# One two-bank PSUM tile and one copy for the transposed exponentials of a graph attention

### What does this kernel compute?

```python
def gat_layer(x, graph, W, b):
    h = x @ W
    s = jnp.einsum('bnd,bmd->bnm', h, h) * graph
    s = jnp.where(s == 0.0, NEG_INF, s)
    a = jax.nn.softmax(s, axis=2)
    return jnp.einsum('bnm,bmd->bnd', a, h) + b

heads = jax.vmap(lambda W, b: gat_layer(flow_x, graph, W, b))(Wh, bh)   # 8 heads
...
out = gat_layer(x, graph, W_out, b_out)
```

### What was edited?

The two PSUM tiles of one bank (`turned[0]`, `turned[1]`) become one tile of two banks. The eight transposes of a step wait once, for the whole tile, and signal once. ScalarE copies all 1024 columns with one instruction. The counts of the semaphores halve accordingly. Both attentions share this class.

```diff
-                self.turned = [ps(f"turned{tag}{k}", [P, HN], ctx) for k in range(2)]
+                self.turned = ps(f"turned{tag}", [P, N], ctx)
...
-                credits = (self.s_used, self.s_used, self.turned_used, self.turned_used, self.exp_ok, self.av_ok,
+                credits = (self.s_used, self.s_used, self.turned_used, self.exp_ok, self.av_ok,
                            self.misc_used, *more)
...
             def turn(self, pe, j, g):
                 pe.wait_ge(self.exp_ok, g + 2)
-                for k in range(2):
-                    pe.wait_ge(self.turned_used, 2 * g + k + 1)
-                    for m in range(4):
-                        c = (4 * k + m) * P
-                        ins = nc.tensor.transpose(self.turned[k][:, m * P:(m + 1) * P],
-                                                  self.score[:, j % 4, c:c + P], ident[:])
-                    ins.then_inc(self.turned_ok, 1)
+                pe.wait_ge(self.turned_used, g + 1)
+                for m in range(T):
+                    ms = slice(m * P, (m + 1) * P)
+                    ins = nc.tensor.transpose(self.turned[:, ms], self.score[:, j % 4, ms], ident[:])
+                ins.then_inc(self.turned_ok, 1)
...
                 if quarter == 0:
-                    pe.wait_ge(self.turned_used, 2 * g_last + 4)
+                    pe.wait_ge(self.turned_used, g_last + 2)
...
             def keep_turned(self, a, j, g, sums_done):
-                for k in range(2):
-                    if j % 4 == 0 and k == 0:
-                        a.wait_ge(self.av_ok, sums_done + 1)
-                    a.wait_ge(self.turned_ok, 2 * g + k + 1)
-                    nc.scalar.activation(
-                        self.prob_t[:, j // 4, 4 * k:4 * k + 4, (j % 4) * P:(j % 4 + 1) * P],
-                        self.turned[k][:].rearrange("p (m n) -> p m n", m=4), ACT.Copy)\
-                        .then_inc(self.turned_used, 1)
+                if j % 4 == 0:
+                    a.wait_ge(self.av_ok, sums_done + 1)
+                a.wait_ge(self.turned_ok, g + 1)
+                nc.scalar.activation(self.prob_t[:, j // 4, :, (j % 4) * P:(j % 4 + 1) * P],
+                                     self.turned[:].rearrange("p (m n) -> p m n", m=T), ACT.Copy)\
+                    .then_inc(self.turned_used, 1)
```

### What did one profiled run look like?

The page is one execution under the profiler, slowest core; times in us unless marked ns, Lnnn a source line. Parts: engine busy times, 40 slices in busy tenths (PEclk is TensorE's granted clock), DMA queues, the critical chain, the costliest instruction groups (busy, mean ns, idle before and its releaser), DMA issues. The chain is left out here.

```text
span 3009.5 us, 47267 instructions
## 1 busy us (share of the span) xinstructions
PE 2675.2 (89%) x13002; PEld 1580.0 (53%) x13002; DVE 2559.3 (85%) x3800; ACT 1848.9 (61%) x3291; POOL 1840.5 (61%) x1357
## 2 busy tenths in 40 slices
PE   5989955999899999989989989998999999799688
PEld 4755544555555555545545545555555554455377
DVE  4267765999999999999999999999999998799822
ACT  4321142677677677767767767776776776577543
POOL 1000001888788788878878878887887888566400
PEclk9989977999999999999999999999999999899899
DMA  3000000000000000000000000000000000000001
GB/s 101 0 15 0 0 0 0 1 0 0 0 0 0 0 0 0 0 0 0 0 0 0 0 0 0 0 0 0 0 0 0 0 0 0 1 0 0 0 0 28
DMA packets 26302, 11.06 MB, mean 4 GB/s; under 512 B 23704, under 2 KB 25248, under 8 KB 26272
## 3 DMA queue, kind: packets, MB, share of 16 engines
q1 hardware_dynamic: 26272, 10.69, 1.5%
HBM read 8.59 MB, written 2.10 MB: 4 GB/s over the span
## 5 line engine op out<-in xcount | busy, mean ns | idle before, releaser
L927 POOL TENSOR_SCALAR zeroh<-scoreh 128x384 f32<-128x384 f32 x514 | 1082.1, 2108 | 328.4 <-DVE scoreh L914 328.3
L946 ACT ACTIVATE scoreh<-scoreh,lowh 128x1024 f32<-128x1024 f32 x513 | 590.3, 1151 | 415.5 <-DVE lowh L933 408.8
L933 DVE CUSTOM_DVE_ANT_0 scoreh<-scoreh,zeroh 128x1024 f32<-128x1024 f32 x513 | 709.7, 1383 | 20.4 <-POOL zeroh L927 20.4
L914 DVE TENSOR_TENSOR scoreh<-s_psh,adjs 128x1024 f32<-128x1024 f32 x514 | 623.2, 1212 | 6.5 <-PE s_psh L884 2.6
L894 PEld LDWEIGHTS turnedh<-ident,scoreh 128*128 128x128 f32 x4096 | 464.5, 141 | 290.1 <-ACT prob_th L956 213.6
L894 PE MATMUL turnedh<-ident,scoreh 128*128 128x128 f32 x4096 | 554.6, 279 | 49.8 <-ACT prob_th L956 43.3
L904 PE MATMUL o_psh<-prob_th,valuesh 128*64 128x512 f32 x2064 | 558.2, 620 | 1.2 <-ACT o_raw L1103 1.2
L956 ACT ACTIVATE prob_th<-turnedh 128x512 f32<-128x512 f32 x1024 | 545.1, 582 | 0.0
L920 DVE TENSOR_SCALAR zeroh<-scoreh 128x640 f32<-128x640 f32 x514 | 460.4, 896 | 0.1
L883 PE MATMUL s_psh<-xx_hh,uh 128*128 (+1 forms) x1030 | 452.5, 439 | 1.4 <-DVE uh L1243 1.4
L884 PE MATMUL s_psh<-xx_lh,uh 128*128 (+1 forms) x1030 | 407.6, 396 | 0.0
(11 more groups left out here) (202 smaller groups left out, 3840.0 us busy)
## 6 DMA issues: line engine op xcount, KB each, us to landing
adjs<-in_adj SPq DMA_DIRECT2D x8, 512.0 KB, 7.4
res<-in_x SPq DMA_DIRECT2D x8, 256.0 KB, 4.9
out<-res SPq DMA_DIRECT2D x8, 256.0 KB, 2.6
w_heads<-in_L_gnn_Wh SPq DMA_DIRECT2D x2, 256.0 KB
w_rows<-in_L_gnn_weight SPq DMA_DIRECT2D x1, 512.0 KB, 5.0
w_rows<-in_L_gnn_weight SPq DMA_DIRECT2D x2, 256.0 KB, 5.7
wh_rows<-in_L_gnn_Wh SPq DMA_DIRECT2D x1, 256.0 KB
w_heads<-in_L_gnn_W_out SPq DMA_DIRECT2D x1, 256.0 KB
```

The source lines that it names most:

```text
L914: nc.vector.tensor_tensor(self.score[:, j % 4, :], self.s_ps[j % 2][:], adjs[:, j, :], ALU.mult)\
L927: nc.gpsimd.tensor_scalar(self.zero[:, j % 2, cols], self.score[:, j % 4, cols], 0.0, -NEG_INF, ALU.is_equal, ALU.mult).then_inc(self.zero ...
L933: nc.vector.tensor_tensor_reduce(self.score[:, j % 4, :], self.score[:, j % 4, :], self.zero[:, j % 2, :], 1.0, 3.0e38, ALU.add, ALU.min, ...
L946: nc.scalar.activation(self.score[:, j % 4, :], self.score[:, j % 4, :], ACT.Exp, scale=-1.0, bias=self.low[:, slot, j:j + 1], accum_out=s ...
```

### What were the times without the change?

| what | value |
|---|---|
| median of the runs | 3009.38 us |
| profiled execution, its span | 3009.5 us |
| busy: TensorE (PE) | 2675.2 us (89%) |
| busy: VectorE (DVE) | 2559.3 us (85%) |
| busy: ScalarE (ACT) | 1848.9 us (61%) |
| busy: GpSimd (POOL) | 1840.5 us (61%) |
| copies of the heads, L956 | 1024 of 582 ns mean |
| exponentials of the heads, L946 | 513 of 1151 ns mean |
| transposes of the heads, L894 | 4096 of 279 ns mean, overlapped |

### What happened to the run time?

New time over old: 1.004, so close to no change.

The changed kernel takes 3025.48 us (median of 5 runs, 3021.76 to 3025.83) against 3010.44 us before (5 runs beside it, 3005.85 to 3015.94). The ratio is 1.004, 95% interval 1.0028 to 1.0053: by it the change costs about 12 us (8 to 16), while the two medians lie 15.0 us apart. The profiled executions have spans of 3009.5 us before and 3019.7 us after.

A forecast was written before the change was run, and what follows sets the result against it. The prediction took VectorE to set the pace in the two attentions (busy 383.19 of 400 us). To 3009 us it added 32 us of stall (72 passes at 0.45 us) less some 4 us saved: 3037 us, range 3010 to 3068.

The forecast's parts named there:

- the wait for the whole copy: In both attentions, a step's first four transposes lose their start under the previous copy's second half: 0.4 to 0.5 us later.
- the instruction saved: One ScalarE instruction and one handshake fewer in each of 576 steps; little won, some 4 us in all.
- one stretch of a pass has no room for late transposes: Two successive steps' scores had 0.2 us and nothing to spare before VectorE; other steps seen had 0.5 to 1.4 us.
- a VectorE stall of 0.45 us per pass counts in full: Late scores stall VectorE about 0.45 us in each of 72 passes of both attentions, adding 32 us.
- The way to the other side: Single copy saves 0.1 us in two binding steps of 72 passes, transposes fall into slack: 2995 us; faster by over 0.2%: 0.10.

### Why was the prediction right in its direction and too high in its size?

It forecast 3037 us, 27 us slower, by one chain: the first four transposes can no longer start while the second half of the previous copy runs, the scores behind them come late, VectorE waits. The kernel got slower, 3025.48 against 3010.44 us; the ratio of 1.004 (interval 1.0028 to 1.0053) makes that about 12 us.

**The main cause of the slowdown is the wait for the whole copy.** With the two copies of 512 columns kept and only that wait added, the kernel took 3022.97 us, by its ratio 1.0042 times the kernel before, and VectorE waited 24.7 us for scores in the heads, against 2.6 us before and 25.8 us with the change. No part of the loss is seen that comes from the number of copies.

**That the instruction saved would bring little: right.** The pair of copies took 1.06 us, the single copy 1.00, and ScalarE had idle time. I took off 4 us for it; nothing shows that it was worth that, since the kernel with two copies and the added wait had the same pass (30.94 us, against 30.95).

**That one stretch of a pass has no room for late transposes: right.** The prediction held that two steps of a pass had almost nothing to spare before VectorE's multiplication of the scores. In each ordinary pass (one that begins no new batch) VectorE now waits at just these two, which had 0.2 us and 0.05 us. With the scores made ahead of the transposes, the rest of the change kept, the waits fell to 2.2 us and the pass to 30.80 us.

**The step that failed is that a VectorE stall of 0.45 us per pass counts in full.** Its size was about right: the two multiplications came 0.26 and 0.27 us late, 0.54 in all before rounding (each start against the end of the operation before it, less the 0.08 us by which these overlap in other steps). But the ordinary pass grew by only 0.13 us, from 30.82 to 30.95. I read VectorE's busy time (383.19 of 400 us) as work. Part of it was waiting in disguise. A mask, VectorE's operation behind each search for zeros, takes 1.21 us alone, but it took 1.33 and 1.74 us in the two steps where it started while GpSimd was in tensor-tensor work: a sum, and the first of two diagonal products. The stall makes VectorE arrive later, and those masks take 1.22 and 1.46 us. That gives back 0.12 and 0.29 us, 0.41 of 0.54, and 0.13 is left. Over the heads, the masks fell from 709.7 to 683.8 us, 26 us, where VectorE came 34 us late in 64 passes (the profile counts 23 us of new waits, since it leaves out the 0.08 us at each).

Followed in time, the second delay is hidden altogether. The second mask ends 1.08 us behind the end of GpSimd's first diagonal product, before (1710.79 behind 1709.71) as after (1714.48 behind 1713.40), and that product ends a fixed time, 1.67 us, behind GpSimd's search for zeros, which itself ends 1.35 us behind the first mask. Of the first delay 0.12 us are hidden, for which the first mask was held anyway by GpSimd's sum. Only 0.26 - 0.12 = 0.14 us reaches the next pass.

The Trainium skill, page "SBUF — State Buffer", section "SBUF: two separate sides", states that VectorE and GpSimd share one pair of SBUF ports as an exclusive lock: whichever starts first, a GpSimd operation or a VectorE operation with two SBUF inputs (this one only against a GpSimd operation that reads SBUF), holds it for the whole instruction, and the other is fully blocked. For GpSimd's tensor-tensor work this case's trace agrees. A mask reads two tiles in SBUF, and its end is tied to the end of the sum or product that it met: 1.08 us behind it, whether 0.26, 0.38 or 0.66 us of that operation were left when it started. The stretch is 0.13 us less than what was left, and a mask that started 0.13 us before the sum's end took nothing more. The multiplication has one input in PSUM and took 1.22 us beside the diagonal product. But one mask of each pass doesn't fit: it started with 1.32 us left of a search for zeros, which reads SBUF too, and ended only 0.09 us behind it, after 1.41 us. There the measurement decides against full blocking; why this meeting differs stays open, and the change doesn't touch it.

That GpSimd's work did the hiding is borne out by cutting it: with the diagonal products and the sum shrunk, nearly every mask took its 1.21 to 1.25 us, the single copy cost 37.4 us over the pair (2921.39 against 2883.98 us), and the pass grew by 0.45 us for 0.44 us of new delay. VectorE is faster there and its waits fall on other steps, so this shows that a delay counts in full where hardly a mask is stretched, and not how large the delay would have been. The share of the hiding, 0.41 of 0.54 us, is read from the traces of the two kernels.

**The sum, put right.** 56 ordinary passes of the heads at 0.13 us are about 7.5 us; the seven passes that begin a new batch together got about 1 us shorter (37.5 to 37.3 us in the mean), which I hadn't counted and can't explain; the output attention got 4.7 us longer, where I had 8 x 0.45 = 3.6; 0.9 us came back between the stages. That is about 10 us, the 10.2 us between the profiled executions, against the 28 that I had summed. The output attention loses by the same cause: with the two copies kept and only the wait added it took 247.8 us, against 242.3 before and 247.0 with the change, and with the scores made early in the heads alone its 247.0 us stayed.

**The way to the other side**, that the late transposes fall into slack after all and the shorter copy wins 14 us, did not happen: about three quarters of the delay in the heads was absorbed, but by another engine's blocking and not by slack before the scores, and the shorter copy won nothing that can be seen.

### What carries over to other kernels?

When two half-size handshakes are merged into one, look for the engine that starts under the second half: here 0.06 us of ScalarE time was bought with about 0.5 us of TensorE's start in steps that wait for a copy (its transposes start 1.15 us behind the copy's start instead of 0.63). Before counting a new stall on the busiest engine in full, compare the duration of its operations at each place of the loop with their shortest: what lies above it (here up to 0.53 us per mask) can be waiting for another engine. If it is, a delay in front of it costs nothing until that is used up, as long as the other engine isn't made later by the same delay. If a producer queues late work behind a wait, putting the work that others need ahead of the wait removes the stall; here that only won back the loss.

### What did the runs show that I had not expected?

- VectorE's masks of 128 x 1024 took 1.21, 1.33, 1.41, 1.46 or 1.75 us, each value at its own step of nearly every pass. Those above 1.21, save the 1.41, ended 1.08 us behind the end of the GpSimd tensor-tensor operation that they met; with that work cut the mean was 1.22 us and the kernel took 2884 us instead of 3013.
- It goes the other way too: GpSimd's search for zeros of 128 x 384 took 2.33 to 2.46 us where it started under a mask, and 1.49 us at its shortest; of two equal diagonal products the first took 1.04 us and the second, which started under a mask, 2.02 us.
- Two copies of 512 columns back to back took 1.06 us and not twice 0.58, so merging them saves 0.06 us, not a whole fixed cost.
